# Shift matmuls ahead of value matmuls in each attention step, and zero rows under the 48 of the score contraction

## The chip, the cores and the metric

The kernel runs on one core of a Trainium2 chip. TensorE (PE) multiplies matrices into PSUM banks; VectorE (DVE), ScalarE (ACT) and GpSimd (POOL) work on tensors; SyncE (SP) issues the DMAs. Each engine has its own list of instructions and goes through it in order; the engines wait for one another on semaphores. The metric is the device time of one execution in microseconds. Times are the median of several runs.

## The reference

The input x has 8 batches of 512 tokens of 128 numbers. One block is computed, and added to x:

```python
xn = _layernorm(x, axis=-1)
s = _L0_attn_ref(xn, Wq, Wk, Wv, Wo)        # 16 heads of 8, window of 64 keys up to the query's own
g = _silu(_L0_ffn_ref(xn, ...))             # 16 experts (4 chosen per token) and a shared one
x = x + s * g
```

In the attention each query sees the 64 keys that end at its own position; `scores = einsum(q, kw) / hd ** 0.5`, keys before the start are masked out, then a softmax over the window and the weighted sum of the values, and the product with Wo. The change touches the attention alone; the expert part (routing, gate, up and down projections) stands ahead of it in time.

## The kernel before

The program has two passes. The first goes through 72 chunks of the expert part (9 per batch: the shared expert and eight pairs of experts). A chunk c has on TensorE gate and up matmuls (`gate_up`), the spread of the routing weights (`weigh`, a matmul with 80 rows, L1139), one piece of other work (`misc`: transposes, router logits, the q, k and v projections), and the down projection of chunk c - 3 (`down`). The hidden values are split into a high and a low part: ScalarE writes the high one (L634), GpSimd the low one (`low_part`, L489), and `down` waits for it (`hlo_ok`). The projections are split into three bf16 parts each and go through scratch tensors in device memory: SyncE writes them (`parts_out`, L304 to L321) and loads them back as stacks.

The second pass is the attention, in steps of 64 queries: step k of batch b, j = 8b + k. The score contraction stacks 6 products of parts of q and k by 8 numbers of a head, which makes 48 rows (`ROWS`). The stacks `q_stack` and `k_stack` have 128 partitions of which rows 0 to 47 are loaded; two units per batch (steps 0 to 3 and 4 to 7) alternate between two buffers. `k_stack[1]` lies in the memory of `shared1`, which holds the normalised tokens of the last two batches until the last chunk's up matmul; `q_stack` holds the router's working tensors until both routing groups are done (`c3_ok`).

A step on TensorE, in program order (`step`, the second one in the listing), works on several steps of the pipeline at once. For each half of the heads `scores` puts the mask into a bank (L1197, 512 columns) and adds eight heads' scores (L1199, 64 columns each); a bank is free once the exponential of two steps before has read it (`prob_ok`). `values(j - 3)` multiplies the high and low part of the probabilities with the values (L1231, L1232, 16 matmuls); it waits for GpSimd's low parts (`plo_ok`). `shift(j - 1)` subtracts each row's maximum by 32 matmuls of 32 columns (L1213); it waits for VectorE's `max_low` (`nm_ok`). Then follow a piece of the output projection (two matmuls L1242 when k is even, a transpose back L1246 when it is odd), the transpose of the normalised rows of step j - 4 (L1237), and the transpose of the row maxima of step j (L1206).

VectorE in a step: two `row_max` over the new score banks (L949), the reciprocal of the denominators of step j - 3 (L973, which waits for both halves of `values`), the sum over parts (L977), `minus_max` (L956, which waits for L1206), `normalise` (L984), `max_high` (L962), a product or sum of the output (L992 or L997), and `max_low` (L966), which releases `shift` in the next step. ScalarE: two exponentials after the shift (L662), two copies of transposed rows (L679), two casts to the high part (L669). GpSimd: two subtractions to the low part (L521).

The steps of batch 0 are written out, those of batches 1 to 7 run in a loop of eight steps, and six more drain the pipeline. SyncE loads the second unit of batch 0 (`load_stack(0, 1, None)`) when the last up matmul is done (`up_ok`), and the later units when their buffers come free. What sets the order around the change is only the order in which the code is written.

Of the kernel before, what the change touches and what calls it, by code (L numbers as in the profile page):

```python
# [28 lines left out]
ALL_CHUNKS = BATCH * CHUNKS  # L29

FIRST = 4
ROUTE_GROUPS = ((0, FIRST), (FIRST, BATCH))
# [4 lines left out]
BLK = WINDOW  # L37
# [14 lines left out]
ROWS = len(PRODUCTS) * HD  # L52
# [14 lines left out]
def build(nc, x, wq, wk, wv, wo, gate_k, gate_b, w_gate, w_up, w_down, sw_gate, sw_up, sw_down, out):  # L67
    f32, f32r = mybir.dt.float32, mybir.dt.float32r
# [7 lines left out]
    with ctx:  # L76
        def sb(name, shape, dt):
            return ctx.enter_context(nc.sbuf_tensor(name, shape, dt))

        def sem(name):  # L80
            return ctx.enter_context(nc.semaphore(name))

        def wait(eng, s, v):
# [44 lines left out]
        q_stack = [sb(f"q_stack{u}", [P, HEADS, UNIT], bf16) for u in range(2)]  # L128
        k_stack0 = sb("k_stack0", [P, HEADS, BLK + UNIT], bf16)
        shared1 = sb("shared1", [P, HEADS * (BLK + UNIT) // 2], f32r)  # L130
        k_stack = [k_stack0[:, :, :], shared1[:, :].bitcast(bf16).rearrange("r (h t) -> r h t", h=HEADS)]
# [57 lines left out]
        const_ok, pool_step, dve_step, const_in = (sem(n) for n in ("const_ok", "pool_step", "dve_step", "const_in"))  # L189
        stats_ok, aggr_ok, std_ok, rstd_ok, xn_ok, centred_ok = (sem(n) for n in  # L190
            ("stats_ok", "aggr_ok", "std_ok", "rstd_ok", "xn_ok", "centred_ok"))
        var_ok, power_ok = sem("var_ok"), sem("power_ok")
        identb_ok, erow_ok, wt_ok, wt_hi_ok, wt_split = (sem(n) for n in ("identb_ok", "erow_ok", "wt_ok", "wt_hi_ok", "wt_split"))
        gk_hi_ok, gk_split = sem("gk_hi_ok"), sem("gk_split")
        stage_hi, stage_lo = sem("stage_hi"), sem("stage_lo")
# [2 lines left out]
        c3_ok, ct_ok, c_ok = (sem(n) for n in ("c3_ok", "ct_ok", "c_ok"))  # L198
# [6 lines left out]
        gate_ok, up_ok, weigh_ok, sil_ok, su_ok, hid_ok, hhi_ok, hlo_ok, down_ok = (sem(n) for n in  # L205
            ("gate_ok", "up_ok", "weigh_ok", "sil_ok", "su_ok", "hid_ok", "hhi_ok", "hlo_ok", "down_ok"))
# [63 lines left out]
        def _(sp):  # L270
# [54 lines left out]
            def unit_of(scr, b, u):  # L325

                if isinstance(b, int):
                    return scr[2 * b + u]
                return scr[bass.ds(2 * b + u, 1)]

            def load_stack(b, u, used):
                if used is not None:
                    sp.wait_ge(score_ok, used)
                drop = (lambda ap: ap) if isinstance(b, int) else (lambda ap: ap.rearrange("o r h t -> (o r) h t"))
                sp.dma_start(k_stack[u][0:ROWS, :, :], drop(unit_of(k_scr, b, u))).then_inc(stack_in[u], 16)
                sp.dma_start(q_stack[u][0:ROWS, :, :], drop(unit_of(q_scr, b, u))).then_inc(stack_in[u], 16)
# [29 lines left out]
            sp.wait_ge(const_in, 16 * 2 * BATCH)  # L366
            for n, count in enumerate(WRITES):
                sp.wait_ge(scr_out[n], 16 * count)
            load_stack(0, 0, None)
            for u in range(2):  # L370
                load_values(0, u, None)
            for b in (BATCH - 2, BATCH - 1):
                parts_out(b)
            sp.wait_ge(up_ok, ALL_CHUNKS)
            load_stack(0, 1, None)
            for n, count in enumerate(WRITES):
                sp.wait_ge(scr_out[n], 16 * count * BATCH)
# [8 lines left out]
        def _(pool):  # L386
            steps = [0]

            def then(ins):

                steps[0] += 1
                ins.then_inc(pool_step, 1)
                pool.wait_ge(pool_step, steps[0])
# [13 lines left out]
            for n in range(PARTS):  # L407
                rows = expert_at[n * CPART:n * CPART + EXPERTS, :]
                last = nc.gpsimd.affine_select(out=rows, in_=rows, compare_op=ALU.not_equal, fill=1.0, base=0,
                                               pattern=[[-1, EXPERTS]], channel_multiplier=1)  # L410
# [30 lines left out]
            def window_masks():  # L441
                then(nc.gpsimd.memset(mask_t[:, :], 0.0))
                then(nc.gpsimd.memset(mask_first[:, :], 0.0))
                then(nc.gpsimd.memset(mask_first[0:BLK, 0:BLK], NEG))
                then(nc.gpsimd.memset(ident_q[:, :, :], 0.0))

                for m, cols, base, step in ((mask_t, slice(0, BLK), -1, 1), (mask_t, slice(BLK, None), 0, -1),
                                            (mask_first, slice(BLK, None), 0, -1)):
                    then(nc.gpsimd.affine_select(out=m[0:BLK, cols], in_=m[0:BLK, cols], compare_op=ALU.is_ge, fill=NEG,
                                                 base=base, pattern=[[step, BLK]], channel_multiplier=-step))  # L450
                then(nc.gpsimd.affine_select(out=ident_q[:, :, :], in_=ident_q[:, :, :], compare_op=ALU.not_equal, fill=1.0,
                                             base=0, pattern=[[0, POS], [-1, BLK]], channel_multiplier=1))
                then(nc.gpsimd.memset(nm[0][:, :], 0.0))
                nc.gpsimd.memset(nm[1][:, :], 0.0).then_inc(const_ok, 1)

            def pass2_constants(c):

                b, f = divmod(c, CHUNKS)
                if b == 2 and f % 2 == 0 and f // 2 < PIECES:
                    rows_of_halves(f // 2)  # L460
                if b == 3 and f == 0:
                    window_masks()

            def part3(n, b):
                pool.wait_ge(part2_ok[n], b + 1)
                if n < 2:
                    nc.gpsimd.tensor_tensor(qk_part[n][:, 2, :], rest[n], qk_part[n][:, 1, :], ALU.subtract).then_inc(part3_ok[n], 1)
                else:
                    nc.gpsimd.tensor_tensor(v_tok[:, :, :, 2 * HD:3 * HD], heads_view(rest[2]), v_tok[:, :, :, HD:2 * HD],
                                            ALU.subtract).then_inc(part3_ok[2], 1)  # L470
# [14 lines left out]
            def low_part(c, k):  # L485
                h = k % HBUFS
                pool.wait_ge(hhi_ok, c + 1)
                wait(pool, down_ok, c - HBUFS + 1)
                nc.gpsimd.tensor_tensor(h_lo[h][:, :], hid[h][:, :], h_hi[h][:, :].bitcast(f32),  # L489
                                        ALU.subtract).then_inc(hlo_ok, 1)  # L490
# [18 lines left out]
            for c in range(ALL_CHUNKS):  # L509
# [3 lines left out]
                    parts_of(c - 1)  # L513
                pass2_constants(c)
            low_part(ALL_CHUNKS - 1, ALL_CHUNKS - 1)


            def half_block(n, k):
# [516 lines left out]
        def _(pe):  # L1035
            mm = nc.tensor.matmul
# [151 lines left out]
            def scores(b, k):  # L1188
                u, at = k // UNIT_BLOCKS, k % UNIT_BLOCKS * BLK
                if k % UNIT_BLOCKS == 0:  # L1190
                    pe.wait_ge(stack_in[u], 16 * STACK_LOADS * (b + 1))
                for h in range(HALVES):
                    n = (b * BLOCKS + k) * HALVES + h
                    wait(pe, prob_ok, n - SBANKS + 1)
                    dst = ps_s[(k * HALVES + h) % SBANKS]
                    mask = mask_first if k == 0 else mask_t
                    mm(dst[:, :], mask[:, :], ident_q[:, :, :].rearrange("r h q -> r (h q)"), start=True, stop=True)  # L1197
                    for pos, head in enumerate(heads(h)):
                        last = mm(dst[:, pos * BLK:(pos + 1) * BLK], k_stack[u][0:ROWS, head, at:at + 2 * BLK],  # L1199
                                  q_stack[u][0:ROWS, head, at:at + BLK], start=False, stop=True, skip_group_check=True)  # L1200
                    last.then_inc(score_ok, 1)

            def max_transpose(j, k):
# [4 lines left out]
            def shift(j, k):  # L1208
                pe.wait_ge(nm_ok, j + 1)
                for h in range(HALVES):  # L1210
                    for row in range(2 * POS):
                        cols = slice(row * BLK // 2, (row + 1) * BLK // 2)
                        last = mm(ps_s[(k * HALVES + h) % SBANKS][:, cols], head_row[:, h * 2 * POS + row, :], nm[k % 2][:, :],  # L1213
                                  start=False, stop=True, skip_group_check=True)
                    last.then_inc(shift_ok, 1)
# [40 lines left out]
            def step(b, k, first=False, tail=False):  # L1256
                j = b * BLOCKS + k

                def has(lag):
                    return not (first and k < lag) and not (tail and k >= lag)  # L1260
                if not tail and not (first and k == 0):
                    scores(b, k)
                if has(PV_LAG):
                    values(b if k >= PV_LAG else b - 1, (k - PV_LAG) % BLOCKS, j - PV_LAG)
                if has(1):
                    shift(j - 1, k - 1)
                if first and k == OUT_LAG:
                    pe.wait_ge(g_ok, BATCH)
                if has(OUT_LAG):
                    out_b, t = b if k >= OUT_LAG else b - 1, (k - OUT_LAG) % BLOCKS // 2  # L1270
                    if k % 2 == 0:
                        project_out(out_b, t)
                    else:
                        tokens_back(out_b, t)
                if has(O_LAG):
                    rows_transpose(j - O_LAG, (k - O_LAG) % 2)
                if not tail:
                    max_transpose(j, k)
# [28 lines left out]
```

## Time and profile before

| | |
|---|---|
| median of 3 runs | 456.84 us (456.21 to 458.84) |
| the profiled execution | 460.98 us, its span 459.3 us |
| busy, share of the span | PE 91%, PEld 72%, DVE 78%, POOL 66%, ACT 64% |
| mean granted TensorE clock | 0.958 |
| the first pass | up to about 240 us |
| the attention | from 240.54 us (first score matmul) to the end |

Busy time counts an instruction from its start to its end; PEld is the loading of weights, which overlaps the matmuls. Matmuls are pipelined, so that the distance from one start to the next says more than a duration, and a few records of matmuls are missing from the trace (most of the first mask matmuls of a step are, though the loading of their weights is there).

### The profile page before, as it was taken

The numbers are of one execution on the slowest core, as the hardware profiler recorded it, in microseconds if no ns is written. First come the engines' busy times: TensorE is split into PE (matmuls) and PEld (weight loads), VectorE is DVE, ScalarE is ACT, GpSimd is POOL, SyncE is SP. The second block draws the span as 40 slices with busy tenths as digits, with TensorE's granted clock in tenths as the row PEclk, the third lists the DMA queues.
The fourth block names the chain that finished last, engine by engine and source line by source line (L and its number), as shares of the span: only waits on it lengthen the run. The fifth ranks groups of instructions, "written<-read, shape, count | busy, mean of one in ns | idle before, by whom it ended". The sixth has DMA issues, their size and how long they took to land.

```text
span 459.3 us, 15538 instructions
## 1 busy us (share of the span) xinstructions
PE 416.4 (91%) x5465; PEld 328.8 (72%) x5528; DVE 357.6 (78%) x929; ACT 294.0 (64%) x622; POOL 301.0 (66%) x282
## 2 busy tenths in 40 slices
PE   7987999998889999999997898799899989998984
PEld 6864777776667777777775677677777777777772
DVE  6597666579898655665657689799999999999993
ACT  3514465554546566666757477688887888787883
POOL 3205978796956766666664466577777777777773
PEclk9698999999999999999999589899999999999996
DMA  8730222202223624459539257175655657473500
GB/s 197 200 71 0 70 77 69 67 20 61 68 71 94 196 75 140 137 159 241 152 103 183 42 108 138 49 146 103 124 109 105 120 120 127 101 144 80 95 11 18
DMA packets 57312, 48.08 MB, mean 105 GB/s; under 512 B 14400, under 2 KB 53696, under 8 KB 55744
## 3 DMA queue, kind: packets, MB, share of 16 engines
q1 hardware_dynamic: 57280, 47.68, 45.0%
q8 instruction: 17, 0.28, 0.3%
q14 instruction: 15, 0.12, 0.1%
HBM read 24.85 MB, written 22.81 MB: 104 GB/s over the span
## 4 chain that ended last, share of the span: by engine, by line
PE 69%; DVE 10%; POOL 7%; issue 7%; DMA 2%; ACT 2%; SPq 1%; POOLq 1%; ACTq 0%; DVEq 0%
PE bank L1213 10%; PE bank L1199 10%; PE bank L1040 9%; PE bank L1042 9%; PE bank L1041 9%; PE bank L1197 4%; PE bank L1231 4%; POOL h_lo L489 3%; PE bank L1232 3%; PE bank L1242 2%; PE bank L1139 2%; DMA q_stack<-q_scr 2%; POOL head_row L438 1%; PE bank L1206 1%; PE bank L1237 1%
## 5 line engine op out<-in xcount | busy, mean ns | idle before, releaser
L489 POOL TENSOR_TENSOR h_lo<-hid,h_hi 128x512 fp32r<-128x512 f32 x72 | 93.7, 1305 | 49.3 <-ACT h_hi L634 46.3
L521 POOL TENSOR_TENSOR work<-sil,work 128x512 f16<-128x512 f32 x64 | 72.8, 1158 | 32.6 <-ACT work L669 32.6
L521 POOL TENSOR_TENSOR work<-hid,work 128x512 f16<-128x512 f32 x64 | 72.8, 1158 | 32.3 <-ACT work L669 31.8
L949 DVE TRANSPOSE_TENSOR_REDUCE mx<-bank 128x16 f32<-128x512 f32 x128 | 84.5, 697 | 8.0 <-PE bank L1199 4.8
L905 DVE TENSOR_TENSOR sil<-sil,bank 128x512 f32<-128x512 f32 x64 | 43.9, 686 | 49.1 <-PE bank L1042 38.5
L629 ACT ACTIVATE sil<-bank 128x512 f32<-128x512 f32 x72 | 42.9, 596 | 43.7 <-PE bank L1042 43.0
L1213 PE MATMUL bank<-nm,head_row 128*128 128x32 bf16 x2048 | 61.3, 177 | 0.1
L1213 PEld LDWEIGHTS bank<-nm,head_row 128*128 128x128 bf16 x2048 | 56.1, 96 | 0.3 <-DVE nm L966 0.2
L634 ACT CAST h_hi<-hid 128x512 fp32r<-128x512 f32 x72 | 44.2, 613 | 17.0 <-DVE hid L908 16.9
L662 ACT ACTIVATE hid<-bank 128x512 f32<-128x512 f32 x64 | 34.7, 595 | 23.3 <-PE bank L1213 19.2
L908 DVE TENSOR_TENSOR hid<-sil,bank 128x512 f32<-128x512 f32 x64 | 44.0, 687 | 3.4 <-PE bank L1139 1.2
L662 ACT ACTIVATE sil<-bank 128x512 f32<-128x512 f32 x64 | 34.7, 595 | 18.2 <-PE bank L1213 17.4
L1231 PE MATMUL bank<-v_win,work 128*128 128x50 bf16 x512 | 37.0, 188 | 3.2 <-POOL work L521 2.4
L1040 PE MATMUL bank<-h_hi,dn_hi 128*128 128x512 f32 x72 | 36.1, 502 | 3.1 <-POOL h_lo L489 3.1
L669 ACT CAST work<-sil 128x512 f16<-128x512 f32 x64 | 36.4, 616 | 0.7
L669 ACT CAST work<-hid 128x512 f16<-128x512 f32 x64 | 36.4, 616 | 0.7
L1232 PE MATMUL bank<-v_win,work 128*128 128x50 bf16 x512 | 36.1, 186 | 0.7 <-issue 0.7
L1199 PE MATMUL bank<-q_stack,shared 48*128 48x64 bf16 x512 | 27.4, 197 | 9.7 <-issue 6.2
L1231 PEld LDWEIGHTS bank<-v_win,work 128*128 128x128 f16 x512 | 29.6, 97 | 8.0 <-ACT work L679 3.2
L1199 PE MATMUL bank<-q_stack,k_stack 48*128 48x64 bf16 x512 | 25.8, 191 | 9.0 <-ACT sil L662 5.5
L977 DVE TENSOR_REDUCE o_sum<-bank 128x128 f32<-128x384 f32 x64 | 31.6, 494 | 0.0
L1199 PEld LDWEIGHTS bank<-q_stack,shared 48*128 48x128 bf16 x512 | 19.5, 98 | 16.4 <-issue 16.4
(208 smaller groups left out, 1068.6 us busy)
## 6 DMA issues: line engine op xcount, KB each, us to landing
v_win<-v_scr SPq DMA_DIRECT2D x16, 400.0 KB, 3.2
q_stack<-q_scr SPq DMA_DIRECT2D x16, 384.0 KB, 7.4
k_stack<-k_scr SPq DMA_DIRECT2D x8, 480.0 KB, 5.8
shared<-k_scr SPq DMA_DIRECT2D x8, 480.0 KB, 5.7
v_scr<-v_tok SPq DMA_DIRECT2D x8, 400.0 KB, 2.5
q_scr<-qk_part SPq DMA_DIRECT2D x16, 192.0 KB, 2.4
x_all<-in_L_attn_x SPq DMA_DIRECT2D x8, 256.0 KB, 3.6
q_scr<-qk_part SPq DMA_DIRECT2D x16, 128.0 KB, 2.3
```

The costliest lines, as they stand in the source:

```text
L489: nc.gpsimd.tensor_tensor(h_lo[h][:, :], hid[h][:, :], h_hi[h][:, :].bitcast(f32), ALU.subtract).then_inc(hlo_ok, 1)
L521: nc.gpsimd.tensor_tensor(p_lo[k], prob[k][:, :], p_hi[k], ALU.subtract).then_inc(plo_ok, 1)
L634: nc.scalar.copy(h_hi[c % HBUFS][:, :], hid[c % HBUFS][:, :]).then_inc(hhi_ok, 1)
L662: nc.scalar.activation(prob[at][:, :], ps_s[at][:, :], ACT.Exp).then_inc(prob_ok, 1)
L669: nc.scalar.copy(p_hi[at], prob[at][:, :]).then_inc(phi_ok, 1)
L908: nc.vector.tensor_tensor(h, s, ps_c[c % 2][:, :], ALU.mult).then_inc(hid_ok, 1)
L949: nc.vector.tensor_reduce(mx[k % 2][:, h * 2 * POS:(h + 1) * 2 * POS], ps_s[(k * HALVES + h) % SBANKS][:, :].rearrange("p (n q) -> p n q", ...
L1040: mm(dst, a_hi, b_hi, start=start, stop=False)
L1199: last = mm(dst[:, pos * BLK:(pos + 1) * BLK], k_stack[u][0:ROWS, head, at:at + 2 * BLK], q_stack[u][0:ROWS, head, at:at + BLK], start=Fal ...
L1213: last = mm(ps_s[(k * HALVES + h) % SBANKS][:, cols], head_row[:, h * 2 * POS + row, :], nm[k % 2][:, :], start=False, stop=True, skip_gro ...
L1231: mm(dst, p_hi[at][:, cols], v, start=True, stop=False)
L1232: last = mm(dst, p_lo[at][:, cols], v, start=False, stop=True)
```

## The change

In `step`, `shift` is called before `values`. The score matmuls take all 128 partitions of the stacks, and so the rows below the 48 have to be zero: GpSimd clears `k_stack[0]` and the two `q_stack` in chunks 36, 40 and 44 of the first pass, and `k_stack[1]` after its last low part and the last up matmul. SyncE waits for these (`zero_ok`) ahead of the first loads.

```diff
@@ block.sync
+            sp.wait_ge(zero_ok, 2)
             load_stack(0, 0, None)
...
-            sp.wait_ge(up_ok, ALL_CHUNKS)
+            sp.wait_ge(zero_ok, 3)
             load_stack(0, 1, None)
@@ block.gpsimd, pass2_constants
+                if b == 4 and f == 0:
+                    then(nc.gpsimd.memset(k_stack[0].rearrange("r h t -> r (h t)").bitcast(f32), 0.0))
+                if b == 4 and f in (4, 8):
+                    pool.wait_ge(c3_ok, len(ROUTE_GROUPS))
+                    nc.gpsimd.memset(q_stack[f // 8][:, :, :].rearrange("r h t -> r (h t)").bitcast(f32), 0.0).then_inc(zero_ok, 1)
@@ block.gpsimd, after the chunks
             low_part(ALL_CHUNKS - 1, ALL_CHUNKS - 1)
+            pool.wait_ge(up_ok, ALL_CHUNKS)
+            nc.gpsimd.memset(k_stack[1].rearrange("r h t -> r (h t)").bitcast(f32), 0.0).then_inc(zero_ok, 1)
@@ block.tensor, scores
-                        last = mm(dst[:, pos * BLK:(pos + 1) * BLK], k_stack[u][0:ROWS, head, at:at + 2 * BLK],
-                                  q_stack[u][0:ROWS, head, at:at + BLK], start=False, stop=True, skip_group_check=True)
+                        last = mm(dst[:, pos * BLK:(pos + 1) * BLK], k_stack[u][:, head, at:at + 2 * BLK],
+                                  q_stack[u][:, head, at:at + BLK], start=False, stop=True, skip_group_check=True)
@@ block.tensor, step
+                if has(1):
+                    shift(j - 1, k - 1)
                 if has(PV_LAG):
                     values(b if k >= PV_LAG else b - 1, (k - PV_LAG) % BLOCKS, j - PV_LAG)
-                if has(1):
-                    shift(j - 1, k - 1)
```

TensorE's list in step 1 of the loop's body, before. The lines L1199 are scores, L1231 and L1232 values, L1213 the shift, L1246 the transpose of the output projection; `ISA` and `REGISTER_ALU` belong to the waits.

```order
L1199 MATMUL bank<-q_stack,k_stack 128x64 x8
L1225 ISA [waits otc_ok]
L1231 MATMUL bank<-v_win,work 128x50 [waits plo_ok]
L1232 MATMUL bank<-v_win,work 128x50
...
L1213 MATMUL bank<-nm,head_row 128x32 [waits nm_ok]
L1213 MATMUL bank<-nm,head_row 128x32 x31
L1245 REGISTER_ALU
L1246 MATMUL bank<-ident,work 128x128 [waits z_ok]
```

The same place after the change (its lines are 8 further down in the file: L1207 scores, L1221 the shift, L1239 and L1240 values).

```order
L1207 MATMUL bank<-q_stack,k_stack 128x64 x8
L1221 MATMUL bank<-nm,head_row 128x32 [waits nm_ok]
L1221 MATMUL bank<-nm,head_row 128x32 x31
L1233 ISA [waits otc_ok]
L1239 MATMUL bank<-v_win,work 128x50 [waits plo_ok]
L1240 MATMUL bank<-v_win,work 128x50
...
L1253 REGISTER_ALU
L1254 MATMUL bank<-ident,work 128x128 [waits z_ok]
```

The wait for the maxima (`nm_ok`) now stands directly behind the scores, and the values behind it; the output projection follows the values instead of the shift.

GpSimd's list from the last chunk into the attention, before.

```order
L469 TENSOR_TENSOR v_tok<-work,v_tok 128x64x8 [waits part2_ok2]
L489 TENSOR_TENSOR h_lo<-hid,h_hi 128x512 [waits down_ok,hhi_ok]
L521 TENSOR_TENSOR work<-sil,work 128x512 [waits phi_ok] x2
L521 TENSOR_TENSOR work<-hid,work 128x512 [waits phi_ok] x2
L524 UNCONDITIONAL_BRANCH
```

The same place after the change.

```order
L475 TENSOR_TENSOR v_tok<-work,v_tok 128x64x8 [waits part2_ok2]
L495 TENSOR_TENSOR h_lo<-hid,h_hi 128x512 [waits down_ok,hhi_ok]
L523 MEMSET shared 128x2560 [waits up_ok]
L529 TENSOR_TENSOR work<-sil,work 128x512 [waits phi_ok] x2
L529 TENSOR_TENSOR work<-hid,work 128x512 [waits phi_ok] x2
L532 UNCONDITIONAL_BRANCH
```

One memset has come in between the last low part and the first subtraction of the attention; the other three stand among the low parts of chunks 35 to 44.

## Rows read from the trace of the kernel before

**Rows 1.** Timeline, VectorE: start us, duration us, engine, line, operation, out<-in, shapes, count

```profile
301.51 0.18 DVE L966 TENSOR_TENSOR nm<-nm_f,nm 32x32 bf16<-32x32 f32 x1
...
326.26 0.18 DVE L966 TENSOR_TENSOR nm<-nm_f,nm 32x32 bf16<-32x32 f32 x1
```

**Rows 2.** Timeline, all engines, about one step; in brackets idle time before, and releaser

```profile
328.11 0.10 PEld L1197 LDWEIGHTS bank<-ident_q,mask_t 128*128 128x128 bf16 x1 [0.18 <-ACT sil L662]
...
328.77 0.39 PE L1197 MATMUL bank<-ident_q,mask_t 128*128 128x512 bf16 x1
...
329.10 0.40 PE L1199 MATMUL bank<-q_stack,k_stack 48*128 48x64 bf16 x8
329.33 0.18 DVE L966 TENSOR_TENSOR nm<-nm_f,nm 32x32 bf16<-32x32 f32 x1
...
329.43 0.20 PE L1231 MATMUL bank<-v_win,work 128*128 128x50 bf16 x1
...
329.85 0.95 PE L1213 MATMUL bank<-nm,head_row 128*128 128x32 bf16 x32
...
330.51 1.08 ACT L662 ACTIVATE hid<-bank 128x512 f32<-128x512 f32 x2 [0.51 <-PE bank L1213]
...
331.16 0.10 PEld L1197 LDWEIGHTS bank<-ident_q,mask_t 128*128 128x128 bf16 x1
...
332.70 2.27 POOL L521 TENSOR_TENSOR work<-hid,work 128x512 f16<-128x512 f32 x2 [0.79 <-ACT work L669]
```

**Rows 3.** Timeline, TensorE, the 80-row matmul of the expert part and its neighbours

```profile
150.15 0.39 PE L1042 MATMUL bank<-xt_hi,up_lo 128*128 128x512 f32 x1
150.38 0.39 PE L1139 MATMUL bank<-c_part,expert_row 80*128 80x512 bf16 x1
...
150.85 0.40 PE L1041 MATMUL bank<-xt_lo,wt_hi 128*128 128x512 f32 x1
```

**Rows 4.** Timeline, TensorE and VectorE, a step in which VectorE waits for the values

```profile
277.68 0.18 PE L1232 MATMUL bank<-v_win,work 128*128 128x50 bf16 x1
...
277.97 0.26 DVE L973 RECIPROCAL o_rec<-bank 128x16 f32<-128x16 f32 x1
278.15 0.49 DVE L977 TENSOR_REDUCE o_sum<-bank 128x128 f32<-128x384 f32 x1
```

**Rows 5.** Timeline, VectorE, the normalisation and the last operation of an early step

```profile
266.09 0.27 DVE L984 TENSOR_TENSOR o_norm<-o_sum,o_rec 128x128 f32<-128x128 f32 x1
...
266.68 0.18 DVE L966 TENSOR_TENSOR nm<-nm_f,nm 32x32 bf16<-32x32 f32 x1
```

**Rows 6.** Timeline, GpSimd and VectorE, in the step of rows 2

```profile
326.60 2.28 POOL L521 TENSOR_TENSOR work<-hid,work 128x512 f16<-128x512 f32 x2 [1.08 <-ACT work L669]
...
327.85 0.49 DVE L977 TENSOR_REDUCE o_sum<-bank 128x128 f32<-128x384 f32 x1
...
328.26 0.26 DVE L956 TENSOR_REDUCE nm_f<-bank 32x32 f32<-32x128 f32 x1
...
328.45 0.57 DVE L984 TENSOR_TENSOR o_norm<-o_sum,o_rec 128x128 f32<-128x128 f32 x1
```

**Rows 7.** Start of the attention (timeline; one stretch's busy times and granted clock); two groups of GpSimd

```profile
240.47 1.26 POOL L489 TENSOR_TENSOR h_lo<-hid,h_hi 128x512 fp32r<-128x512 f32 x1
...
243.82 0.58 SPq L335 DMA_DIRECT2D shared<-k_scr  x1
...
253.09 0.55 PE L1199 MATMUL bank<-q_stack,shared 48*128 48x64 bf16 x8 [2.36 <-DMA q_stack<-q_scr]
...
257.22 0.60 PE L1199 MATMUL bank<-q_stack,shared 48*128 48x64 bf16 x8 [0.36 <-ACT hid L662]
...
254.00:256.00 2.00, 2.00 (x50) 1.80 (x50) 1.50 (x4) 0.03 (x1) 0.27 (x1) 0.50 0.78 120
...
L402 POOL MEMSET c_tok<- 128x1280 f32 x1 | 1.2, 1164 | 0.1
...
L489 POOL TENSOR_TENSOR h_lo<-hid,h_hi 128x512 fp32r<-128x512 f32 x72 | 93.7, 1305 | 49.3 <-ACT h_hi L634 46.3
```

More of the change, by code:

```diff
@@ L191, in build @@
             ("stats_ok", "aggr_ok", "std_ok", "rstd_ok", "xn_ok", "centred_ok"))
-        var_ok, power_ok = sem("var_ok"), sem("power_ok")
+        var_ok, power_ok, zero_ok = sem("var_ok"), sem("power_ok"), sem("zero_ok")
         identb_ok, erow_ok, wt_ok, wt_hi_ok, wt_split = (sem(n) for n in ("identb_ok", "erow_ok", "wt_ok", "wt_hi_ok", "wt_split"))
```

## Prediction, made before the changed kernel was run

> **What bounds the kernel now.** I read the stretches by time first, then one attention step in the timeline of all engines, then the waits. From 301.51 to 326.26 us the last vector operation of a step (L966, the low part of the negated row maxima) comes round once per pass of the loop, eight steps later: 24.75 us [rows 1]. A plain step is 3.05 us, as from one load of the mask's weights to the next at 331.16 [rows 2]; the missing 0.3 us is the loop's turn. In such a step two things run in circles. TensorE goes from matmul to matmul and stands at most 0.18 us, for ScalarE's exponential that frees a score bank [rows 2]. VectorE looks busy throughout, but part of that is a wait shown as busy: its product L984 at 328.45 takes 0.57 us and ends at 329.02, 0.14 after GpSimd's pair of subtractions (326.60 + 2.28 = 328.88) [rows 6], whereas at 266.09 it takes 0.27 and the next operations follow at once [rows 5]: 0.59 us from L984 to L966 there, 0.88 (328.45 to 329.33) here. So TensorE is the bound, VectorE has 0.29 us a step in hand, and the shift matmuls (L1213) start 0.34 us after the maxima are ready (329.33 + 0.18 to 329.85), because the values stand ahead of them [rows 2].
>
> **Zero rows.** The score matmuls come in eights at two places of a step. From the mask's matmul of 512 columns to the first score matmul it is 0.33 us (328.77 to 329.10), and from there to the first value matmul 0.33 again [rows 2]. In the expert part a matmul of 80 rows and 512 columns stands between matmuls of 128 rows: 0.23 us after its forerunner, and 0.47 for it and the next [rows 3]. So passing to fewer than 128 rows is not dear as such, passing to 48 is: about 0.10 us going in (0.33 less 0.23) and about as much coming out (eight score matmuls spaced like the values' 0.026 would need 0.22). Four such passages a step make 0.40 us. The operation with 128 rows isn't in the trace: between nothing saved and 0.40 saved per step I take 0.40, since the 80 rows are the nearest. The Trainium skill (TensorEngine Tiling (Array Packing), Key Properties) says that changing the tiling mode drains the engine, and its configurations step from 64 rows to 128; by that rule 48 rows are another mode, 80 are not, and all of the 0.40 goes; by the rows alone it could be less.
>
> TensorE's own step then falls from 3.05 to 2.65 us. That alone would hand the bound to VectorE.
>
> **The order.** Now the shift goes first and the values behind it, and this makes a new circle, which I add up from L966 to L966: L966 itself 0.18; its signal to TensorE, which no row shows with TensorE idle, between 0 and the 0.11 that the way from TensorE to VectorE takes (277.68 + 0.18 to 277.97), taken as 0.07 [rows 2, 4]; 32 shift matmuls 0.80 (their 0.95 less the last one's 0.18, and one spacing) [rows 2]; 16 value matmuls, 0.39 to the start of the last (329.43 to 329.85 less a spacing) [rows 2]; from there to the reciprocal 0.29, and 0.18 on to the sum over parts, read where VectorE did wait for the values [rows 4]; then 0.41 to the negated maximum and 0.19 to L984 [rows 6]; 0.59 to L966, unhindered [rows 5]. Sum 3.10 us. Today the values are finished long before VectorE wants them; in the new order the reciprocal of step j stands behind shift and values of the same step, and everything that VectorE does after it waits along. What is gained on TensorE becomes waiting there: its 2.65 us leave 0.45 idle ahead of each shift. The clock stays at its upper level, I assume, since the same matmuls are done in about the same time.
>
> Eight steps of 3.10 make 24.80, and the turn of the loop, 0.3 us today, hides in TensorE's idle time: 24.80 against 24.75, over seven passes +0.35 us. With the signal at 0 or 0.11 it is -3.6 or +2.6.
>
> **The rest.** The first batch runs at the lower clock after the wait for the second half's queries at 253.09: granted 0.50 from 254 us on, and steps of 4.13 us (253.09 to 257.22), bound by TensorE [rows 7]. Here the 0.40 is real, for three steps, -1.3 in all (0 to -3, if the clock comes back sooner). GpSimd's new memsets: 1280 words took 1.16 us, so 2560 take 2.3 and 2048 take 1.9 [rows 7]. The last follows the low part that ends at 241.73 and is over at 244.06, and only then does SyncE issue the loads that it issued at 243.82: +0.3, straight into that wait [rows 7]; behind them on SyncE stand the next batch's loads, which are needed only a batch later. Three memsets, 6.1 us, fall into the expert part, where GpSimd idled 49.3 us ahead of 72 low parts, 0.7 each [rows 7]. The down-projection runs three chunks behind, so they cost between 0 and 6.1; I take 0.3, the first one alone meeting a dense stretch. If that cover is gone, the low part is late for TensorE by the memset's 2.3.
>
> Sum: +0.35 - 1.3 + 0.3 + 0.3 = -0.35 us. The profiled execution took 460.98 us; it would take 460.6. The median of the timed runs is 456.84, and the same step gives 456.5. About 0.5%, 2.3 us, is what can be told from no change.
>
> **Rivals.** First, faster: VectorE is the bound at last. If the values reach it in time (matmuls spaced closer, a shorter signal), its step is 3.05 less the 0.29 of L984, 2.76, and seven passes of eight give 16 us: 440.6, or something between there and 453. For it: VectorE stands next in line today, with its operations end to end. Against it: shift, values and hand-over alone take 1.48 (0.80 + 0.39 + 0.29), and none of the operations that follow them in the circle can start earlier.
>
> Second, slower: a collision on the port between VectorE and GpSimd. In the circle L966 starts 2.85 us after the first shift matmul (0.80 + 0.39 + 0.29 + 0.18 + 0.41 + 0.19 + 0.59). GpSimd's pair starts 0.66 us (329.85 to 330.51) plus 2.19 us (330.51 to 332.70) after it: 2.85 as well [rows 2]. In even steps, where two more matmuls of the output projection stand ahead of the transpose that ScalarE copies, GpSimd comes later and all is well; in odd ones hundredths decide. L966 reads two tensors of SBUF as L984 does, and L984 was held to the end of a running subtraction. Starting second, L966 would be held for one, 1.14 us (2.28 / 2) and 0.14: 28 odd steps by 1.2 are +34 us, 490; a few of them, and it lies between 460 and 490. It decides where GpSimd is first by any margin. The Trainium skill (SBUF — State Buffer, Who interferes with whom) says that a VectorE instruction with two SBUF inputs contends with a GpSimd instruction that reads SBUF and that issue order decides who blocks; the 0.14 us at L984 agree with that.
>
> Third, the zero rows save nothing. Then TensorE keeps its 3.05 under a circle of 3.10, the turn of the loop is no longer hidden (7 x 0.3 = 2.1) and the slow-clock steps gain nothing (1.3): 459.9. For it: only the 80-row matmul speaks for the saving.
>
> **How the numbers follow.** My forecast, 456.5, has 0.59, its own range 453 to 459.5; of this 0.20 lies over 0.5% below 456.84, 0.35 within, 0.04 above. VectorE as the bound 0.12, all faster. The port 0.18, of it 0.16 slower. No saving 0.11: 0.05 within, 0.06 slower. Together faster 0.32, same 0.42, slower 0.26. The range from 450.5 to 464 leaves out the far part of the first rival, 0.08, and of the port, 0.12.
>
> **What would show it.** In the changed profile a plain step of 3.06 to 3.14 us; score matmuls of 128 rows 0.22 to 0.24 us after the mask's start; TensorE idle some 0.4 us ahead of the first shift matmul, waiting for L966; the reciprocal starting about 0.29 us after the last value matmul and named as waiting for it; L984 back to about 0.27 us. Wrong: L966 longer than 0.3 us (the port); no wait before the reciprocal and steps under 3.0 (VectorE); gaps of 0.33 us still around the scores; or a granted clock of 0.50 in the loop.

## The result: slower, against the forecast

The changed kernel takes 474.55 us (median of four runs, 470.66 to 480.5), the kernel before 457.84 in the runs beside them: a ratio of 1.0329, 95% interval 1.0232 to 1.0425. One of the four runs, the 480.5 at a granted clock of 0.938, was in a slower state and is left out of the ratio, as such runs are in all ratios below. The forecast was 456.5 with a range of 450.5 to 464. The profiled execution took 473.85 us with a span of 472.1, where the sum had given 460.6.

The page of the changed kernel, its busy times first:

```profile
span 472.1 us, 15606 instructions
...
PE 409.7 (87%) x5528; PEld 328.7 (70%) x5528; DVE 364.3 (77%) x929; ACT 298.5 (63%) x622; POOL 309.5 (66%) x286
```

TensorE has fallen from 91% to 87%, VectorE's busy time has grown from 357.6 to 364.3 us over the same 929 instructions. The waits of the attention from 300 to 440 us say who waits for whom (us in total, times, longest):

```profile
PEld bank L1221 <- DVE nm L974: 30.1, 42, 1.6
PE bank L1221 <- DVE nm L974: 25.2, 42, 1.5
...
DVE o_rec L981 <- PE bank L1240: 7.1, 36, 0.2
```

L1221 is the shift, L974 the low part of the negated maxima (L966 before; PE's and DVE's lines of the attention lie 8 further down), L1240 the values, L981 the reciprocal. The circle of the prediction is there: TensorE waits for VectorE ahead of the shift, VectorE for the values ahead of the reciprocal. One step in the timeline:

```profile
327.96 0.18 DVE L974 TENSOR_TENSOR nm<-nm_f,nm 32x32 bf16<-32x32 f32 x1
328.12 2.27 POOL L529 TENSOR_TENSOR work<-hid,work 128x512 f16<-128x512 f32 x2 [2.11 <-ACT work L677]
...
328.20 0.96 PE L1221 MATMUL bank<-nm,head_row 128*128 128x32 bf16 x32 [0.41 <-DVE nm L974]
...
329.40 0.18 PE L1240 MATMUL bank<-v_win,work 128*128 128x50 bf16 x1
...
329.69 0.26 DVE L981 RECIPROCAL o_rec<-bank 128x16 f32<-128x16 f32 x1 [0.20 <-PE bank L1240]
329.79 0.38 PE L1205 MATMUL bank<-ident_q,mask_t 128*128 128x512 bf16 x1
...
330.00 0.40 PE L1207 MATMUL bank<-q_stack,k_stack 128*128 128x64 bf16 x8
...
330.24 0.38 PE L1205 MATMUL bank<-ident_q,mask_t 128*128 128x512 bf16 x1
...
330.47 0.27 DVE L992 TENSOR_TENSOR o_norm<-o_sum,o_rec 128x128 f32<-128x128 f32 x1
330.67 0.16 DVE L970 CAST nm<-nm_f 32x32 bf16<-32x32 f32 x1
330.80 0.29 DVE L1005 TENSOR_TENSOR work<-bank,x_all 128x128 f32<-128x128 f32 x1
331.10 1.15 POOL L529 TENSOR_TENSOR work<-sil,work 128x512 f16<-128x512 f32 x1 [0.71 <-ACT work L677]
331.12 1.18 DVE L974 TENSOR_TENSOR nm<-nm_f,nm 32x32 bf16<-32x32 f32 x1
```

The first score matmul follows the mask's after 0.21 us, not 0.33 [rows 2], and the second half's mask follows it after 0.24 (330.00 to 330.24). From one L974 to the next it is 3.16 us (327.96 to 331.12). But the second L974 takes 1.18 us and not 0.18: GpSimd's subtraction started 0.02 us earlier, and L974 ends with it (331.10 + 1.15 = 332.25, against 331.12 + 1.18 = 332.30). In the step before, L974 started 0.16 us ahead of GpSimd and took 0.18. Of its 64 executions in the kernel 12 are that long, eleven at 1.18 to 1.19 and one, in the first batch, at 1.09.

In the odd steps from the third batch on the two start within hundredths of each other, as in these two cases:

```profile
338.38 0.18 DVE L974 TENSOR_TENSOR nm<-nm_f,nm 32x32 bf16<-32x32 f32 x1
338.39 1.19 POOL L529 TENSOR_TENSOR work<-sil,work 128x512 f16<-128x512 f32 x1 [0.62 <-ACT work L677]
```

```profile
350.92 1.15 POOL L529 TENSOR_TENSOR work<-sil,work 128x512 f16<-128x512 f32 x1 [0.64 <-ACT work L677]
350.93 1.18 DVE L974 TENSOR_TENSOR nm<-nm_f,nm 32x32 bf16<-32x32 f32 x1
```

In the first L974 is 0.01 us ahead and is not held, and GpSimd's subtraction takes 1.19 us instead of 1.15; in the second GpSimd is 0.01 us ahead and L974 is held. Counting steps of a pass from 0, GpSimd is 0.01 to 0.02 us ahead in step 1 of all seven passes, and L974 is held in all seven. In step 7 they are within 0.01, and it is held in four of the seven. In steps 3 and 5 L974 is ahead in every pass, from the third batch on by 0.01 to 0.05, and is never held.

The passes of the loop show the sum; these rows answer [rows 1]:

```profile
327.96 0.18 DVE L974 TENSOR_TENSOR nm<-nm_f,nm 32x32 bf16<-32x32 f32 x1
...
355.14 0.18 DVE L974 TENSOR_TENSOR nm<-nm_f,nm 32x32 bf16<-32x32 f32 x1
```

27.18 us, where it was 24.75. Counted in first low parts of a batch, from that of the third batch to that of the eighth, five passes take 133.9 us (300.79 to 434.67) against 123.8 (301.51 to 425.28): +10.1, of which eight long L974 of 1.0 us each make 8, and five times 0.4 the rest. Ahead of that the changed kernel is 0.7 us early, and behind it it loses another 3.4, with two long L974 at 437.82 and 458.28 and a granted clock of 0.50 from 440.8 to 444.2.

### The profile page after: what moved, and what is told of

The parts are those of the page before. It is cut to its first block, busy times and chain, and to the rows that moved or that the text cites. A ratio compares the mean times of both kernels' runs of the same rounds, so it can differ in the third digit from the quotient of the medians.

```text
span 472.1 us, 15606 instructions
## 1 busy us (share of the span) xinstructions
PE 409.7 (87%) x5528; PEld 328.7 (70%) x5528; DVE 364.3 (77%) x929; ACT 298.5 (63%) x622; POOL 309.5 (66%) x286
## 4 chain that ended last, share of the span: by engine, by line
PE 51%; DVE 27%; issue 11%; POOL 7%; DVEq 1%; ACT 1%; DMA 1%; POOLq 1%; ACTq 0%
PE bank L1221 12%; PE bank L1048 9%; PE bank L1050 9%; PE bank L1049 9%; DVE nm L974 5%; DVE o_sum L985 3%; POOL h_lo L495 3%; PE bank L1239 3%; PE bank L1240 3%; PE bank L1147 2%; DVE nm_f L964 2%; DVE o_norm L992 2%; DVE nm L970 2%; DVE o_rec L981 1%; POOL head_row L439 1%
## 5 line engine op out<-in xcount | busy, mean ns | idle before, releaser
L1221 PE MATMUL bank<-nm,head_row 128*128 128x32 bf16 x2048 | 62.1, 177 | 36.8 <-DVE nm L974 34.7
L1221 PEld LDWEIGHTS bank<-nm,head_row 128*128 128x128 bf16 x2048 | 55.7, 96 | 44.3 <-DVE nm L974 42.0
L1205 PE MATMUL bank<-ident_q,mask_t 128*128 128x512 bf16 x112 | 43.7, 391 | 1.2 <-DMA q_stack<-q_scr 1.2
L1239 PE MATMUL bank<-v_win,work 128*128 128x50 bf16 x512 | 35.6, 186 | 1.9 <-POOL work L529 1.3
L1240 PE MATMUL bank<-v_win,work 128*128 128x50 bf16 x512 | 35.6, 185 | 0.0
L687 ACT COPY work<-bank 64x64 f32<-64x64 f32 x128 | 26.5, 207 | 12.0 <-PE bank L1245 7.3
L1239 PEld LDWEIGHTS bank<-v_win,work 128*128 128x128 f16 x512 | 29.7, 97 | 2.6 <-ACT work L687 1.9
L981 DVE RECIPROCAL o_rec<-bank 128x16 f32<-128x16 f32 x64 | 16.5, 257 | 18.2 <-PE bank L1240 17.6
```

Source lines behind the costliest of these rows:

```text
L1239: mm(dst, p_hi[at][:, cols], v, start=True, stop=False)
L1240: last = mm(dst, p_lo[at][:, cols], v, start=False, stop=True)
```

## The experiments

Theory at this point: the zero rows do what they should; the order costs, first by the circle, and then because it brings L974 and GpSimd's pair to the same moment, where L974, which reads two tensors of SBUF, is held to the end of a running subtraction. Rivals: the zero rows or their memsets cost; the long L974 waits for something else.

**The two halves of the change.** Three kernels take it apart. Zero rows and memsets in the old order:

```
-                if has(1):
-                    shift(j - 1, k - 1)
                 if has(PV_LAG):
                     values(b if k >= PV_LAG else b - 1, (k - PV_LAG) % BLOCKS, j - PV_LAG)
+                if has(1):
+                    shift(j - 1, k - 1)
```

> The changed kernel with the values ahead of the shift again, as before; zero rows and memsets stay. Theory (the order is what costs, the zero rows are good): TensorE's own step is 2.65 us, the values are ready long before VectorE wants them, and VectorE becomes the bound with a step between 2.76 us (nothing of its product held by GpSimd) and 2.95 us (part of it still held), against 3.05 before and 3.13 after. Eight steps take 22.1 to 23.6 us, and the time is 440 to 452 us, the likeliest 447. The low part of the maxima takes 0.18 us in every step. Rival (the zero rows or their memsets cost, or bring GpSimd into VectorE's way by the shorter TensorE step): 458 us or more, with low parts of over 1 us here too.

Measured: 448.05 us (447.09 to 452.6), a ratio of 0.9814 (0.9745 to 0.9883): faster, though whether by 2% is not settled. The new order alone, the same swap the other way round in the kernel before:

> The kernel before with only the shift put ahead of the values; scores contract over 48 rows, no memsets are added. Theory: the circle from the low part over shift, values and reciprocal is as long as in the changed kernel, 3.13 us, TensorE's own 3.05 us lie under it, and GpSimd's pair starts with the low part in odd steps, so some low parts take 1.18 us: 464 to 476 us. Rival (the zero rows set the phase in which the two meet): no low part above 0.3 us, step 3.13, and 458 to 462 us.

Measured: 479.56 us (477.63 to 481.25), 1.0461 (1.0413 to 1.0508); fifteen long L966 of 1.09 to 1.19 us. The direction is the theory's, and the time lies above its 464 to 476. And the memsets and their waits alone, with the values ahead of the shift again and 48 rows:

```
-                        last = mm(dst[:, pos * BLK:(pos + 1) * BLK], k_stack[u][:, head, at:at + 2 * BLK],
-                                  q_stack[u][:, head, at:at + BLK], start=False, stop=True, skip_group_check=True)
+                        last = mm(dst[:, pos * BLK:(pos + 1) * BLK], k_stack[u][0:ROWS, head, at:at + 2 * BLK],
+                                  q_stack[u][0:ROWS, head, at:at + BLK], start=False, stop=True, skip_group_check=True)
```

> The kernel before with the four new memsets of GpSimd and the waits of the loads on them, but scores over 48 rows and the old order. Theory (the memsets cost little, and the gain of the old order with zero rows is all the zero rows'): 457 to 460 us, passes of 24.75 us as before, the first score matmul 0.3 us later. Rival (the memsets slow the expert part or shift the first batch): 461 us or more; or, if the start of the first batch is what the zero rows' kernel gained by, 455 or less.

Measured: 459.68 us (457.3 to 464.5, ten runs), 1.0024 (0.9984 to 1.0064). So the memsets cost nothing that can be told, the zero rows gain, and the order loses with 48 rows (+4.6%) as with 128 (1.0329 against 0.9814, +5.2%). The passes, one pair of L974 each, of memsets alone, then of zero rows in the old order:

```profile
324.04 0.18 DVE L974 TENSOR_TENSOR nm<-nm_f,nm 32x32 bf16<-32x32 f32 x1
...
348.79 0.18 DVE L974 TENSOR_TENSOR nm<-nm_f,nm 32x32 bf16<-32x32 f32 x1
```

```profile
318.49 0.18 DVE L974 TENSOR_TENSOR nm<-nm_f,nm 32x32 bf16<-32x32 f32 x1
...
342.13 0.18 DVE L974 TENSOR_TENSOR nm<-nm_f,nm 32x32 bf16<-32x32 f32 x1
```

24.75 and 23.64 us.

**Is it who starts first?** One kernel lets GpSimd start later, by a small copy on ScalarE ahead of its casts; VectorE's code is untouched:

```
...
+                wait(act, idle_ok, b * BLOCKS + j)
+                nc.scalar.copy(idle[:, :], eps[:, :]).then_inc(idle_ok, 1)
                 for h in range(HALVES):
...
                     nc.scalar.copy(p_hi[at], prob[at][:, :]).then_inc(phi_ok, 1)
```

> The changed kernel with one more copy of one column on ScalarE ahead of the two casts of each step (about 0.2 us), so that GpSimd's pair of subtractions starts about 0.2 us later; VectorE's work is untouched. Theory (the low part is held only where GpSimd's subtraction starts first, and in the changed kernel the two start within hundredths): no low part above 0.3 us, passes of the loop take 25.0 to 25.4 us instead of 26.2 to 27.2, and the time is 460 to 465 us. Rival (the hold has nothing to do with who starts first, or the later low parts of the probabilities hold the values instead): passes of 26 us or more, 470 or more.

Measured: 464.18 us (462.55 to 465.06), 1.011 (1.0054 to 1.0166): more work, and 10 us faster than the changed kernel. Its timeline (low part here L978, its cast L974):

```profile
328.29 0.18 DVE L978 TENSOR_TENSOR nm<-nm_f,nm 32x32 bf16<-32x32 f32 x1
328.36 2.27 POOL L531 TENSOR_TENSOR work<-sil,work 128x512 f16<-128x512 f32 x2 [0.71 <-ACT work L681]
...
331.43 0.18 DVE L978 TENSOR_TENSOR nm<-nm_f,nm 32x32 bf16<-32x32 f32 x1
...
331.76 2.27 POOL L531 TENSOR_TENSOR work<-hid,work 128x512 f16<-128x512 f32 x2 [1.12 <-ACT work L681]
```

VectorE is now ahead by 0.07 us or more in every step of the loop, and L978 takes 0.18 in every one; only in the first batch, where GpSimd started 0.14 us ahead, does one take 1.06. The loop's passes take 25.18 or 25.19 us, the price of the circle without the hold: 0.43 above before.

The other way, GpSimd earlier:

```
-                if not (first and j < O_LAG - 1):
-                    o_copy(b, j - O_LAG + 1)
                 for h in range(HALVES):
...
                     nc.scalar.copy(p_hi[at], prob[at][:, :]).then_inc(phi_ok, 1)
+                if not (first and j < O_LAG - 1):
+                    o_copy(b, j - O_LAG + 1)
```

> The changed kernel with ScalarE's casts of a step ahead of its copies of the outputs, so that GpSimd's pair starts some 0.4 us earlier. Theory: GpSimd is first in nearly every step, the low part is held to the end of the first subtraction, 1.16 us less the head start of 0.3 to 0.5, so it takes 0.7 to 0.9 us instead of 0.18 in 40 steps or more; a pass takes 29 to 32 us, and the time is 485 to 510 us. Rival (GpSimd's start does not decide): 476 us or less, low parts as in the changed kernel.

Measured: 567.72 us (566.76 to 568.78), 1.2365 (1.2297 to 1.2434). The direction is the theory's, the size is far beyond it:

```profile
331.35 2.26 POOL L529 TENSOR_TENSOR work<-sil,work 128x512 f16<-128x512 f32 x2 [2.92 <-ACT work L675]
331.39 1.15 DVE L970 CAST nm<-nm_f 32x32 bf16<-32x32 f32 x1
332.46 0.27 DVE L1005 TENSOR_TENSOR work<-bank,x_all 128x128 f32<-128x128 f32 x1
332.76 0.90 DVE L974 TENSOR_TENSOR nm<-nm_f,nm 32x32 bf16<-32x32 f32 x1
```

The cast L970, which reads one tensor, is held as well, for the first subtraction, and then L974 for the second; I had counted one hold a step. In other steps it is the product L992 and then the cast:

```profile
326.11 2.32 POOL L529 TENSOR_TENSOR work<-hid,work 128x512 f16<-128x512 f32 x2 [2.53 <-ACT work L675]
...
326.27 1.15 DVE L992 TENSOR_TENSOR o_norm<-o_sum,o_rec 128x128 f32<-128x128 f32 x1
...
327.34 1.12 DVE L970 CAST nm<-nm_f 32x32 bf16<-32x32 f32 x1
```

Of the 64 executions of each, 60 casts, 32 low parts and 30 products take more than 0.6 us, about two holds a step. GpSimd's own time hardly suffered: 2.26 and 2.32 us for its two subtractions in these rows. The granted clock fell to 0.50 in many stretches (0.50 from 326 to 328 us; mean 0.875 against 0.963), which adds a share I have not taken apart.

**Is it SBUF that L974 waits for?** The negated maxima in PSUM leave it one tensor of SBUF:

```
-        nm_f = sb("nm_f", [HALF_ROWS, BLK // 2], f32)
+        nm_f = bank[7][32:32 + HALF_ROWS, 0:BLK // 2]
```

> The changed kernel with the negated maxima kept in PSUM instead of SBUF, so that the low part reads one tensor of SBUF and not two. Theory (the low part waits for the port that it shares with GpSimd, as it has two SBUF inputs): no low part above 0.4 us any more, even where GpSimd's subtraction starts first; ten stalls of 1.0 us go, passes of the loop take 25.0 to 25.4 us instead of 26.2 to 27.2, and the time is 462 to 466 us. Rival (it waits for something else, such as a semaphore or the shift matmuls that read the same rows): low parts of 1.18 us remain and the time stays at 472 to 476.

Measured: 474.37 us (473.26 to 474.66), 1.0355 (1.0311 to 1.0398): by the time, the rival; by the trace, the theory.

```profile
331.88 0.27 DVE L992 TENSOR_TENSOR o_norm<-o_sum,o_rec 128x128 f32<-128x128 f32 x1
332.18 0.18 DVE L970 CAST nm<-bank 32x32 bf16<-32x32 f32 x1
332.39 0.29 DVE L1005 TENSOR_TENSOR work<-bank,x_all 128x128 f32<-128x128 f32 x1
332.51 2.27 POOL L529 TENSOR_TENSOR work<-sil,work 128x512 f16<-128x512 f32 x2 [0.81 <-ACT work L677]
332.71 0.18 DVE L974 TENSOR_TENSOR nm<-bank,nm 32x32 bf16<-32x32 f32 x1
```

GpSimd starts 0.20 us ahead of L974, and L974 still takes 0.18, as in all 64, with GpSimd 0.2 us ahead in nearly every odd step of the loop: without its second tensor of SBUF it is not held. But the cast, which reads the maxima, and the operation behind it now start later. L970 comes 0.30 us after L992, against 0.20 in the changed kernel, and L1005 0.21 after L970, against 0.13. Both stand on the circle, so each step takes 3.34 us, and the passes 26.68 throughout: ten microseconds saved on the hold were paid again by these later starts. Why they come later with the maxima in PSUM is not taken apart. The Trainium skill (SBUF — State Buffer, Who interferes with whom) says that a VectorE instruction with at most one SBUF input, outside the 2-port modes, does not contend with GpSimd; the 0.18 here agrees.

**Is it the values on the circle?** Half of them ahead of the shift, half behind:

```
-            def values(b, j, m):
+            def values(b, j, m, halves):
...
-                for h in range(HALVES):
+                for h in halves:
...
+                if has(PV_LAG):
+                    values(b if k >= PV_LAG else b - 1, (k - PV_LAG) % BLOCKS, j - PV_LAG, (0,))
                 if has(1):
                     shift(j - 1, k - 1)
                 if has(PV_LAG):
-                    values(b if k >= PV_LAG else b - 1, (k - PV_LAG) % BLOCKS, j - PV_LAG)
+                    values(b if k >= PV_LAG else b - 1, (k - PV_LAG) % BLOCKS, j - PV_LAG, (1,))
```

> The changed kernel with the shift between the two halves of the values: eight value matmuls ahead of it and eight behind. Theory (the order costs by the value matmuls that stand on the circle from the low part to the reciprocal): the circle is 0.20 us shorter than 3.11, so 2.91, about what VectorE needs for its own work; GpSimd's pair starts as long after the shift as ever, so the low part, which then starts some 2.65 us after the shift's first matmul, is always ahead of it and takes 0.18. Passes of 23.3 to 24.0 us, time 446 to 453 us. Rival (any value matmul behind the shift costs the whole, as the reciprocal waits for the last): passes of 25 us, 460 or more; or the two halves cost TensorE a wait of their own for the low parts of the probabilities: between.

Measured: 451.2 us (449.1 to 454.19), 0.9852 (0.9786 to 0.9918): faster than before, whether by 2% not settled, with passes of 23.84 us. Moving eight matmuls, 0.20 us, takes 25.18 to 23.84, 0.17 a step, and the long low parts are gone from the loop. From 300 to 425 us no wait of the reciprocal for the values is left. So what counts is the distance around the circle, not the order as such.

**A version that beats both.** With zero rows in the old order, VectorE's product L992 is still held by GpSimd: 0.41 us on average. The reciprocals in PSUM leave it one tensor of SBUF:

```
-        o_rec = sb("o_rec", [P, HEADS], f32)
...
+        o_rec = [ps_pv[p][:, HEADS * VC:HEADS * (VC + 1)] for p in range(2)]
...
```

> The old order with the zero rows, and in addition the reciprocals kept in PSUM, so that VectorE's product of each step reads one tensor of SBUF and not two. Theory: the product is never held by GpSimd and takes 0.27 us instead of up to 0.57; VectorE's step is 2.76 us, and the time is 438 to 445 us, 2 to 9 less than with the zero rows alone. Rival (the product is long for another reason, or a read of PSUM costs what it saves, or another circle bounds the step by then): within 2 us of the kernel with the zero rows alone.

Measured: 444.61 us (442.8 to 445.52), 0.9708 (0.966 to 0.9756). The groups of VectorE from 301 to 427 us (the last columns are busy us and mean ns), first with the reciprocals in SBUF, then in PSUM:

```profile
L992 DVE TENSOR_TENSOR o_norm<-o_sum,o_rec 128x128 f32<-128x128 f32 x43 | 17.4, 405 | 0.0
```

```profile
L992 DVE TENSOR_TENSOR o_norm<-o_sum,bank 128x128 f32<-128x128 f32 x44 | 11.8, 267 | 0.0
L981 DVE RECIPROCAL bank<-bank 128x16 f32<-128x16 f32 x44 | 10.3, 234 | 0.0
L970 DVE CAST nm<-nm_f 32x32 bf16<-32x32 f32 x44 | 8.7, 197 | 0.0
```

L992 loses 0.14 us; the cast, at 197 ns instead of 161, now meets the end of the subtraction in some steps. Passes fall from 23.65 to 23.00 us, 2.88 a step where 2.76 was expected. VectorE is busy for 122.1 of the 126 us from 301 to 427 and is the bound.

## Why the prediction was wrong, step by step

*Zero rows: right.* The gaps of 0.10 us are gone, going in (329.79 to 330.00, 0.21) and coming out (330.00 to 330.24, 0.24), where [rows 2] have 0.33 for each. That the gain "becomes waiting there" was right too: 25.2 us of TensorE's waits ahead of the shift from 300 to 440, of which nine long L974 of 1.0 us make some 9. Where the order leaves it alone, it is worth 11.6 us by the medians (459.68 to 448.05), taken at different times, and 2.1%, or about 9.6 us, by the two ratios (1.0024 and 0.9814). The Trainium skill (TensorEngine Tiling (Array Packing), Key Properties) says that changing the tiling mode drains the engine; if 48 rows are another mode than 128, the 0.21 and 0.24 agree.

*The circle: right in kind, a little short.* 3.10 was forecast, 3.14 to 3.16 measured (328.29 to 331.43 and 327.96 to 331.12). Shift and values are as summed (328.20 to 329.02, and 0.38 to the start of the last), reciprocal 0.29 behind it as read in [rows 4]. What it is longer by lies from L992 to the low part: 331.12 less 330.47, 0.65 instead of 0.59. Eight steps and the hidden turn of the loop make 25.18 without the port, not 24.80: +3.0 us in seven passes, not +0.35. The kernel with GpSimd later, which has this circle and no hold in the loop, is 1.1% slower than before (464.18 against 459.04 us), so a forecast with this circle and no port would have missed by about 1%.

*The port: the step that failed.* "0.59 to L966, unhindered" was put into the sum, so that a hold of L966 behind GpSimd's subtraction counted for nothing, and the second rival got 0.18. The runs showed 1.18 us instead of 0.18 for L974 in eleven of the loop's 56 steps. Yet the prediction's own two numbers, 2.85 us from the shift to L966 and 2.85 from the shift to GpSimd's pair, said that nothing but hundredths would decide, at 1 us a time. They came out as 2.92 and 2.90 (328.20 to 331.12 and to 331.10). A tie that decides between no change and a loss of 1 us in some of 28 steps deserves more than a chance of 0.18. It happened 12 times, with 1.0 us each: the forecast's price for one (1.2) was near, its "a few of them, and it lies between 460 and 490" was the outcome. In the loop it came in steps 1 and 7, where GpSimd is ahead or level within 0.02 us; why it is behind by as little in steps 3 and 5 is not settled.

*The slow clock: wrong reason.* The stretch of 0.50 from 253.2 to 266.8 us that [rows 7] show did not come in the changed kernel: granted clock 1.00 from 254 to 256. So the first batch takes 24.90 us instead of 29.91, 5 us and not 1.3. It isn't the zero rows: with the memsets alone the first batch takes 25.65. Nor is it the memsets: with the order alone it takes 26.21. In these two kernels the clock is back at 1.00 from 260 to 264, where the kernel before has 0.50. The execution traced there, at 460.98 us, was also slower than that kernel's median, so executions may simply differ; the one trace can't settle it. Ahead of the second half's scores the changed kernel waits a shorter time for the queries (1.42 us ahead of the mask's weights, 2.24 before), but whether that keeps the clock up is open. The loop's first pass lost 3.4 us again, with one long L974 and the clock at 0.50 from 276.9 to 280.3.

*Memsets: right in size.* The first score matmul comes at 240.79 instead of 240.54, and SyncE's load at 244.27 instead of 243.82. Not foreseen: the last memset holds the first batch's first cast on VectorE.

```profile
242.01 2.23 POOL L523 MEMSET shared<- 128x2560 f32 x1
...
243.55 0.73 DVE L970 CAST nm<-nm_f 32x32 bf16<-32x32 f32 x1
```

The cast ends at 244.28, the memset at 244.24. All of this together came to no measurable time in the kernel with the memsets alone.

## What to carry to other kernels

When an order is changed, add up the time from the shared event not only to the next operation of the bound but to every operation on the engines that have been seen to hold each other: where two sums come out equal, the collision is a main case, priced at a whole instruction of the other engine. Here a head start of 0.01 us decided, and a small delay on a third engine was a cure. Taking an operand out of SBUF ended the hold too, but on the circle it added as much distance as it saved; for the reciprocals, in a kernel bound by VectorE's own list, it was a gain. And take a two-part change apart before you judge it: by the ratios to the kernel before, one half was worth -2.1% (0.9814 against 1.0024), the other +5.2% on top of it (1.0329 against 0.9814).

## What the runs showed of the hardware that was not expected

- A cast from SBUF to SBUF on VectorE, with one input, is held by a running GpSimd instruction: it took 1.15 us behind a subtraction, 0.73 behind a memset, which reads nothing, and 0.16 otherwise. The Trainium skill (SBUF — State Buffer, Who interferes with whom) counts casts among the operations that can take the shared pair of ports, and the two rows agree.
- A held operation gets through between GpSimd's two subtractions, though the second follows the first without a gap (2.26 us for both): with GpSimd earlier the cast ended 1.19 us after the first had begun (331.39 + 1.15, less 331.35), and only L974 was held by the second.
- With the maxima in PSUM instead of SBUF, the cast and the operation behind it started 0.10 and 0.08 us later, though their own durations grew by 0.02 at most.
